# Rotary attention: queries of own tokens only, value bias on TensorE, stacked queries in two banks, and warming matmuls placed otherwise at two norms

## The chip, the cores and the metric

The kernel runs on all 8 cores of one Trainium2 chip, with the same program on each and other data. The time is that of the slowest core in device microseconds: 253.49 us is the median of three runs of the kernel before (252.67 to 253.5). The trace is one profiled execution on core 1, the slowest; rows of other cores are named as such.

## What is computed

Four sequences of 512 tokens, 256 features, float32, go through two layers. Each layer is an attention and a mixture of experts, both with a layer norm ahead and a residual:

```python
x = x + L0_attn(_layernorm(x), ...)   # gated linear attention, 8 heads
x = x + L0_ffn(_layernorm(x), ...)    # 8 experts, all computed, weighted by token
x = x + L1_attn(_layernorm(x), ...)   # rotary softmax attention
x = x + L1_ffn(_layernorm(x), ...)    # 16 experts and a shared one
```

The change is in the third line (and in the warming at the second):

```python
xn = rms_norm(x, rms_w)
q = (xn @ wq + bq).reshape(B, S, 16, 16)     # k with wk, bk
v = (xn @ wv + bv).reshape(B, S, 16, 16)
q, k = apply_rope(q), apply_rope(k)
scores = einsum('bshd,bthd->bhst', q, k) / 4 # causal, softmax over t
out = einsum('bhst,bthd->bshd', probs, v)
return out @ wo + bo + residual
```

## The kernel before

**Sharing.** Two cores work on one sequence. Both compute layer 0 and the keys and values of layer 1 for all 512 tokens (four tiles of 128). From the queries of the rotary attention on, each core has two tiles of its own (`OWN`): tiles 0 and 3, or 1 and 2. All cores run one program, so what differs between them is data: tables with zeros for tokens that aren't the core's own.

**Precision.** A float32 product is three matmuls (`mm3`, lines 68 to 72: the rows of lines 71, 72 and 73): both operands are split into a rounded high part and a low part. The high part of a weight chunk is rounded by ScalarE (line 158), the low part subtracted by GpSimd (line 164).

**Order.** Every engine has its own list of instructions, written out by hand in `build`, and waits on semaphores. GpSimd (POOL in the profile) takes, in layer 0's experts: the low parts of weight chunks up to 5; then, once the routing weights are there (`routed`), chunks 6 and 7; then `split_rotary_weights` (in `load_rotary`: round and split `l_w`, copy the selection matrix `l_sel`, round and split `l_wo`); then chunks 8 to 15. TensorE takes a chunk's gate and up products four chunks ahead of its down products: `up(8)`, then `down(3)`, and so on; `product` waits for the chunk's low part.

**Warming.** `keep_clock` (lines 75 to 80, in the rows as L80) issues matmuls that nobody reads, so that TensorE stays active while it waits. At the norm of layer 0's experts (lines 843 to 851) TensorE waits for the first half's `stats`, `var_eps` and `rstd0` with two warming matmuls after each, then turns (transposes) the first half once VectorE has written its `xhat`; after the second half's `rstd0` come one warming matmul and the second turn. VectorE's order there is: moments and roots of the first half, sum and moments of the second, xhat of the first, roots and xhat of the second. At the rotary attention's norm (lines 1379 to 1385) the counts for each half are 3, 5 and 4, and 2 after the turn.

**Rotary attention up to the first scores.** TensorE: the first half of keys (banks 2 and 3) and of one query product (bank 4), then the second halves, the other query product (bank 5), then values of four tiles (banks 0 and 6). VectorE: `angled` adds the bias and multiplies by the table of angles (line 1249), keys 512 wide and queries 512 wide, with zeros for tokens of the other core; the two query products are added (line 1261) and the slots folded to 256 columns (line 1263); high part on ScalarE, low part on VectorE (lines 1129, 1265). Then `keys_stacked(0)` and `queries_stacked(0)` on TensorE spread four heads over the partitions (lines 1409 and 1410), through banks 1 and 7. Two of the four heads' queries are masked and copied out of bank 7 by VectorE (line 1272), then the two others by ScalarE (line 1140), which waits for VectorE (`qs_dve`) because they share the bank. VectorE adds the value bias in four operations (line 1330), then takes the maxima (line 1282) of `scores(0, m)`, m = 0 to 5 (line 1433), which TensorE writes to banks 2 and 3 in turn. The second group's keys are stacked after the second score, its queries after the fourth; ScalarE copies all four heads of that group. GpSimd adds x to xhat (line 1082) once the queries' low part is there.

Of the kernel before, what the change touches and what calls it, by code (L numbers as in the profile page):

```python
# [14 lines left out]
f32 = mybir.dt.float32  # L15
# [7 lines left out]
P = 128  # L23
# [37 lines left out]
W1QA, W1KA, W1V, W1N = 0, 256, 512, 768  # L61
# [3 lines left out]
R_KC, R_KS, R_QC, R_QS, R_SUM, R_HEAD, R_ONES, R_ROW, R_N = 0, 512, 1024, 1536, 2048, 2176, 2180, 2181, 2185  # L65
# [528 lines left out]
def experts(nc, ctx, kept, tag, x, tiles, psum, con, conb, stream, first_chunk, chunks, small, n_exp, route_weights, early, rounded, ahead):  # L594
# [197 lines left out]
    def tensor(pe):  # L792
# [222 lines left out]
PARTS = tuple((t, slice(0, TQ)) for t in range(LAST)) + tuple((LAST, slice(q * P, (q + 1) * P)) for q in range(NS))  # L1015
A1_SEMS = ("x_in stats moments var_eps ln_var rstd0 chain xr xhat xsum xT_psum xT_hi xT_lo "
# [9 lines left out]
def rotary_attention(nc, ctx, kept, x, xo, psum, con, conb, s, weights, stream):  # L1026
# [5 lines left out]
    w, wo, sel, rope, cols, rows, vs, mparts, ready = weights  # L1032
# [7 lines left out]
    qa, qb, qrot = sb("qa", [P, T]), sb("qb", [P, T]), sb("qrot", [P, TQ])  # L1040
# [70 lines left out]
    def scalar(act):  # L1111
# [53 lines left out]

        k_stacked(0)
        q_stacked(0)
        k_stacked(1)
        q_stacked(1)
# [27 lines left out]
    def vector(dve, add_experts):  # L1197
# [49 lines left out]
        def angled(name, m, out, products, bias, table):  # L1247
            dve.wait_ge(s[f"{name}_psum"], m + 1)
            dve.scalar_tensor_tensor(products[m][:, :], bank(out + m), cols[:, bias + m:bias + m + 1], rope[:, table + m * T:table + (m + 1) * T],
                                     ALU.add, ALU.mult).then_inc(s[f"{name}_prod"], 1)  # L1250

        for m in range(2):
            angled("k", m, 2, (ka, kb), 2, R_KC)
        dve.wait_ge(s["k_prod"], 2)
        dve.tensor_tensor(krot[:, :], ka[:, :], kb[:, :], ALU.add).then_inc(s["k_rot"], 1)
        angled("q", 0, 4, (qa, qb), 0, R_QC)
        dve.wait_ge(s["rot_hi"], 1)
        dve.tensor_tensor(krot_lo[:, :], krot[:, :], krot_hi[:, :].bitcast(f32), ALU.subtract).then_inc(s["rot_lo"], 1)
        angled("q", 1, 4, (qa, qb), 0, R_QC)
# [612 lines left out]
```

## Time and profile before

| | us |
|---|---|
| median of 3 runs | 253.49 (252.67 to 253.5) |
| the profiled run, whole | 252.16 |
| its span on core 1, the slowest | 250.0 |
| spans of the 8 cores | 247.7 to 250.0 |
| busy: TensorE matmuls | 230.7 (92%) |
| busy: TensorE weight loads | 185.0 (74%) |
| busy: VectorE | 160.8 (64%) |
| busy: ScalarE | 126.5 (51%) |
| busy: GpSimd | 117.6 (47%) |

The profiled run is one of its own, beside the three timed ones. Times in the trace are microseconds from the span's start. In a row of a timeline stand the start, the duration, the engine (PE is TensorE, DVE VectorE, ACT ScalarE), the line, the operation, what it writes and reads, how many were merged, and in brackets how long the engine was idle before it and what released it. PEclk is the clock that TensorE was granted, as a share of 2.4 GHz; 0.5 is 1.2 GHz. Matmuls overlap, so their starts and not their durations show their pace. The stages in this trace: linear attention to 40 us, layer 0's experts to 120, rotary attention to 184, layer 1's experts to the end.

### The profile page before, as it was taken

How to read it: one execution, taken by the hardware profiler on the slowest of the kernel's cores; microseconds unless marked ns; L12 is line 12 of the kernel's file. 1: busy time of each engine (PE TensorE's matmuls, PEld its weight loads, DVE VectorE, ACT ScalarE, POOL GpSimd, SP SyncE). 2: the span in 40 equal slices, each digit the busy share in tenths (PEclk: the TensorE clock that was granted, in tenths of full speed). 3: DMA queues.
4: the chain of work that ended last, by engine and by line, in shares of the span. 5: the costliest groups of instructions: out<-in, count | busy, mean ns of one | idle time of the engine just before them, and what ended most of it. 6: DMA issues, size and time to landing. Idle time of an engine off the chain costs nothing.

```text
span 250.0 us, 4614 instructions; the slowest of 8 cores (247.7 to 250.0 us)
## 1 busy us (share of the span) xinstructions
PE 230.7 (92%) x1650; PEld 185.0 (74%) x1650; DVE 160.8 (64%) x439; ACT 126.5 (51%) x251; POOL 117.6 (47%) x137
## 2 busy tenths in 40 slices
PE   7798998699999999999899999998978989999994
PEld 2587865487788888898579445564746989999983
DVE  2779777749673635356778778883385976555572
ACT  2579863243444444425351347757624547666341
POOL 7319860200997353549400358405331259998200
PEclk9799999799999999999999999999999999999998
DMA  5889000880023242427600000000029704660001
GB/s 144 265 275 305 30 3 0 272 243 3 0 63 126 67 126 66 127 63 185 195 0 0 0 3 1 0 4 1 3 67 260 242 1 125 185 191 9 3 0 42
DMA packets 10166, 23.07 MB, mean 92 GB/s; under 512 B 2080, under 2 KB 3616, under 8 KB 10016
## 3 DMA queue, kind: packets, MB, share of 16 engines
q1 hardware_dynamic: 10144, 22.79, 30.6%
q8 instruction: 13, 0.21, 0.3%
q14 instruction: 9, 0.07, 0.1%
HBM read 22.52 MB, written 0.26 MB: 91 GB/s over the span
## 4 chain that ended last, share of the span: by engine, by line
PE 71%; DVE 16%; ACT 5%; issue 3%; DMA 2%; POOL 1%; SPq 1%; DVEq 0%; ACTq 0%
PE psum L71 17%; PE psum L73 16%; PE psum L72 16%; PE psum L80 4%; PE psum L1433 3%; DMA con<-in_con 2%; PE psum L1471 2%; PE psum L1457 2%; DVE psum L1282 2%; PE psum L527 2%; DVE x_h_lo L768 1%; PE psum L1460 1%; DVE psum L778 1%; ACT a_q_stack L1140 1%; DVE x_xhat L715 1%
## 5 line engine op out<-in xcount | busy, mean ns | idle before, releaser
L164 POOL TENSOR_TENSOR ring_lo<-ring_raw,ring_hi 128x128 fp32r<-128x128 f32 (+2 forms) x96 | 83.1, 899 | 61.5 <-ACT ring_hi L158 27.8
L71 PE MATMUL psum<-x_xT_hi,ring_hi 128*128 128x256 f32 (+1 forms) x166 | 54.6, 329 | 0.8 <-POOL ring_lo L164 0.7
L72 PE MATMUL psum<-x_xT_lo,ring_hi 128*128 128x256 f32 (+1 forms) x166 | 53.8, 324 | 0.0
L73 PE MATMUL psum<-x_xT_hi,ring_lo 128*128 128x256 f32 (+1 forms) x166 | 53.8, 324 | 0.0
L744 DVE TENSOR_TENSOR x_gat<-psum,x_sil 128x256 f32<-128x256 f32 (+1 forms) x41 | 21.6, 528 | 36.2 <-PE psum L73 35.2
L664 ACT ACTIVATE x_sil<-psum 128x256 f32<-128x256 f32 (+1 forms) x41 | 19.0, 469 | 37.7 <-PE psum L73 37.7
L158 ACT ACTIVATE ring_hi<-ring_raw 128x768 fp32r<-128x768 f32 x41 | 33.9, 846 | 6.4 <-DMA ring_raw<-in_f 6.4
L71 PEld LDWEIGHTS psum<-x_xT_hi,ring_hi 128*128 128x128 f32 x166 | 31.5, 190 | 3.6 <-POOL ring_lo L164 0.9
L73 PEld LDWEIGHTS psum<-x_xT_hi,ring_lo 128*128 128x128 f32 x166 | 31.5, 190 | 2.8
L71 PE MATMUL psum<-ring_hi,x_h_hi 128*128 128x256 f32 x114 | 32.5, 285 | 0.8 <-DVE x_h_lo L768 0.7
L72 PEld LDWEIGHTS psum<-x_xT_lo,ring_hi 128*128 128x128 f32 x166 | 31.5, 190 | 2.2
L72 PE MATMUL psum<-ring_lo,x_h_hi 128*128 128x256 f32 x114 | 31.9, 280 | 0.0
L73 PE MATMUL psum<-ring_hi,x_h_lo 128*128 128x256 f32 x114 | 31.8, 279 | 0.0
L778 DVE TENSOR_TENSOR psum<-psum,x_gat 128x256 f32<-128x256 f32 (+1 forms) x38 | 20.5, 540 | 4.8 <-PE psum L871 2.9
L685 ACT ACTIVATE x_h_hi<-psum 128x256 fp32r<-128x256 f32 (+1 forms) x38 | 18.0, 474 | 10.2 <-DVE psum L778 10.2
L71 PEld LDWEIGHTS psum<-ring_hi,x_h_hi 128*128 128x128 f32 x114 | 21.4, 188 | 2.2 <-DVE x_h_lo L768 1.4
L72 PEld LDWEIGHTS psum<-ring_lo,x_h_hi 128*128 128x128 f32 x114 | 21.4, 188 | 0.5
L768 DVE TENSOR_TENSOR x_h_lo<-psum,x_h_hi 128x256 fp32r<-128x256 f32 (+1 forms) x38 | 20.1, 529 | 2.4 <-ACT x_h_hi L685 2.0
L73 PEld LDWEIGHTS psum<-ring_hi,x_h_lo 128*128 128x128 f32 x114 | 21.4, 188 | 0.0
L80 PE MATMUL psum<-conb 128*128 128x512 bf16 x80 | 20.2, 379 | 0.8 <-DVE x L790 0.8
L1282 DVE CUSTOM_DVE_ANT_0 psum<-psum,conb 128x512 f32<-128x512 f32 (+1 forms) x32 | 17.3, 579 | 2.3 <-PE psum L1433 2.3
L1152 ACT ACTIVATE a_prob<-psum 128x512 f32<-128x512 f32 x24 | 14.3, 599 | 8.0 <-PE psum L1460 7.8
(308 smaller groups left out, 404.9 us busy)
## 6 DMA issues: line engine op xcount, KB each, us to landing
ring_raw<-in_f SPq DMA_DIRECT2D x41, 384.0 KB, 4.0
l_rope<-in_rope SPq DMA_DIRECT2D x1, 1092.5 KB, 9.8
l_w_raw<-in_w SPq DMA_DIRECT2D x1, 768.0 KB, 4.3
con<-in_con SPq DMA_DIRECT2D x1, 528.5 KB, 8.1
x<-in_x SPq DMA_DIRECT2D x2, 256.0 KB, 3.4
a_w_raw<-in_w SPq DMA_DIRECT2D x1, 512.0 KB, 7.7
l_sel_raw<-in_stack SPq DMA_DIRECT2D x1, 512.0 KB, 5.9
l_wo_raw<-in_wo SPq DMA_DIRECT2D x1, 512.0 KB, 7.4
```

What stands on the lines that cost most here:

```text
L71: pe.matmul(out, w_hi, x_hi, start=first, stop=False, skip_group_check=True)
L72: pe.matmul(out, w_hi, x_lo, start=False, stop=False, skip_group_check=True)
L73: return pe.matmul(out, w_lo, x_hi, start=False, stop=last, skip_group_check=True)
L80: pe.matmul(unread, left, right, start=True, stop=True, skip_group_check=True)
L158: act.activation(self.of(c).hi[:, :], self.of(c).raw[:, :], ACT.Copy).then_inc(self.s["high"], 1)
L164: last = pool.tensor_tensor(self.of(c).lo[:, part], self.of(c).raw[:, part], self.of(c).hi[:, part].bitcast(f32), ALU.subtract)
L664: act.activation(sil[c % DEEP][:, :], gate_at(c), ACT.Silu).then_inc(s["silu"], 1)
L685: act.activation(h_hi[c % HB][:, :], h_of(c), ACT.Copy).then_inc(s["h_hi"], 1)
L744: dve.tensor_tensor(gat[c % NG][:, :], up_at(c), sil[c % DEEP][:, :], ALU.mult).then_inc(s["gated"], 1)
L768: dve.tensor_tensor(h_lo[c % HB][:, :], h_of(c), h_hi[c % HB][:, :].bitcast(f32), ALU.subtract).then_inc(s["h_lo"], 1)
L778: dve.tensor_tensor(h_of(c), weights, gat[c % NG][:, :], ALU.mult).then_inc(s["scaled"], 1)
L1282: last = dve.tensor_tensor_reduce(score, score, later, 1.0, -BIG, ALU.add, ALU.max, mx[:, slot, h:h + 1])
```

## The change

- **Queries.** The query weights are stored once for each pairing of tiles (`W1Q`), the copy of the other pairing zero, so that two accumulated products over two tiles each (`TILE_STEP` takes tiles 0 and 3, or 1 and 2) give 256 columns of own queries. The tables, the products and their sum are 256 wide, and the fold is gone. `l_w` has 1024 columns by k instead of 768, the rotary table 1673 instead of 2185.
- **Order of products.** Keys of both halves, then queries, then values of tiles 0 and 1; those of tile 2 after the stacked queries, those of tile 3 after the second score.
- **Value bias.** Two matmuls of one row (ones times the bias's high and low parts) open each tile's accumulation; GpSimd prepares their operands at the end of `split_rotary_weights`. ScalarE copies the values out instead of VectorE.
- **Stacked queries.** The first group's are written to bank 3 for ScalarE and to bank 7 for VectorE; VectorE's two operations become one.
- **Warming.** At the norm of layer 0's experts, two warming matmuls after each of the second half's `stats` and `var_eps`, ahead of the first turn. At the rotary norm 3, 4 and 3 for the first half, 3, 4 and 1 for the second. Most warming before the first scores is gone.

```diff
-W1QA, W1KA, W1V, W1N = 0, 256, 512, 768
+W1Q, W1KA, W1V, W1N = (0, 256), 512, 768, 1024
...
-        for f in range(2):
-            for step in ("stats", "var_eps", "rstd0"):
-                pe.wait_ge(s[step], f + 1)
-                if f == 0 or not by_half:
-                    keep_clock(pe, bank(5), *spare)
-            if f == 1 and by_half:
-                keep_clock(pe, bank(5), *spare, 1)
-            transposed(f)
+        steps = [(step, f, 2) for f in range(2) for step in ("stats", "var_eps", "rstd0")]
+        for step, f, times in steps[:5] if by_half else steps[:3]:
+            pe.wait_ge(s[step], f + 1)
+            keep_clock(pe, bank(5), *spare, times)
+        transposed(0)
+        for step, f, times in (("rstd0", 1, 1),) if by_half else steps[3:]:
+            pe.wait_ge(s[step], f + 1)
+            keep_clock(pe, bank(5), *spare, times)
+        transposed(1)
...
-            if t == 0:
-                act.wait_ge(s["qs_dve"], 1)
             for hh in range(on_act(t)):
-                last = act.activation(q_stack[t % 3][:, hh, :], q_bank(t)[:, 0:TQ], ACT.Copy, scale=head(hh))
+                last = act.activation(q_stack[t % 3][:, hh, :], (bank(3) if t == 0 else q_bank(t))[:, 0:TQ], ACT.Copy, scale=head(hh))
...
+        def values(m):
+            act.wait_ge(s["v_psum"], m + 1)
+            act.activation(vs[:, 2 * m:2 * m + 2, :, 0:DH1], v_bank(m).rearrange("p (i h v) -> p i h v", i=2, h=H1), ACT.Copy).then_inc(s["v_sb"], 1)
+
+        act.wait_ge(ready["pad"], 1)
         k_stacked(0)
         q_stacked(0)
+        values(0)
         k_stacked(1)
+        values(1)
         q_stacked(1)
...
-        step(dve.tensor_tensor(qa[:, :], qa[:, :], qb[:, :], ALU.add))
-        by_slot = qa[:, :].rearrange("p (s j t) -> p s j t", s=NS, j=per_slot)
-        dve.tensor_tensor(qrot[:, :].rearrange("p (s t) -> p s t", s=NS), by_slot[:, :, 0, :], by_slot[:, :, 1, :], ALU.add).then_inc(s["q_rot"], 1)
+        dve.tensor_tensor(qrot[:, :], qa[:, :], qb[:, :], ALU.add).then_inc(s["q_rot"], 1)
...
-            for hh in range(on_act(t), HPT):
-                last = dve.tensor_scalar(q_stack[t % 3][:, hh, :], q_bank(t)[:, 0:TQ], head(hh), None, ALU.mult)
-            last.then_inc(s["qs_dve"], 1)
+            heads = HPT - on_act(t)
+            dve.tensor_tensor(q_stack[t % 3][:, on_act(t):, :], q_bank(t)[:, 0:TQ].unsqueeze(1).broadcast_to([P, heads, TQ]),
+                              rope[:, R_HEAD + on_act(t):R_HEAD + HPT].unsqueeze(2).broadcast_to([P, heads, TQ]), ALU.mult).then_inc(s["qs_dve"], 1)
...
-            for step, times in (("stats", 3), ("var_eps", 5), ("rstd0", 4)):
+            for step, times in (("stats", 3), ("var_eps", 4), ("rstd0", 3 - 2 * f)):
...
-        project(bank(4), W1QA, of(0))
         pe.wait_ge(s["xT_lo"], 2)
         for m in range(2):
             project(bank(2 + m), W1KA + m * P, of(1)).then_inc(s["k_psum"], 1)
-        project(bank(4), W1QA, of(1)).then_inc(s["q_psum"], 1)
-        project(bank(5), W1QA + P, slice(0, T)).then_inc(s["q_psum"], 1)
...
+        for m in range(2):
+            for o, tiles in enumerate(TILE_STEP):
+                for k in range(KC):
+                    col = W1Q[o] + m * P
+                    last = mm3(pe, bank(4 + m)[:, 0:TQ], w.hi[:, k, col:col + P], w.lo[:, k, col:col + P], own_hi[k][:, tiles, :], own_lo[k][:, tiles, :],
+                               (o, k) == (0, 0), (o, k) == (len(OWN) - 1, KC - 1))
+            last.then_inc(s["q_psum"], 1)
+
+        def values(i):
+            out, tt = v_bank(i // 2)[:, (i % 2) * D:(i % 2 + 1) * D], slice(i * P, (i + 1) * P)
+            pe.matmul(out, ones[:, :], bv_hi[:, :], start=True, stop=False, skip_group_check=True)
+            pe.matmul(out, ones[:, :], bv_lo[:, :], start=False, stop=False, skip_group_check=True)
...
+            if t == 0:
+                stacked(t, 0, qrot_hi, qrot_lo, TQ, bank(3))
             stacked(t, 0, qrot_hi, qrot_lo, TQ).then_inc(s["qs_psum"], 1)
...
+        pe.wait_ge(ready["bv"], 1)
+        values(0)
+        values(1)
         pe.wait_ge(ready["sel"], 1)
         pe.wait_ge(s["rot_lo"], 1)
-        keep_clock(pe, bank(3), *spare, 4)
+        keys_stacked(0)
+        keep_clock(pe, bank(2), *spare, 1)
         pe.wait_ge(s["rot_lo"], 2)
-        keys_stacked(0)
         queries_stacked(0)
-        keep_clock(pe, bank(3), *spare, 3)
-        pe.wait_ge(s["ks"], 1)
-        keep_clock(pe, bank(3), *spare, 3)
-        pe.wait_ge(s["qs_dve"], 1)
-        keep_clock(pe, bank(3), *spare, 2)
+        values(2)
         for m in range(NU):
             scores(0, m)
-            if m >= 1:
+            if m == 1:
+                values(3)
+                keys_stacked(1)
+            elif m >= 2:
                 keep_clock(pe, bank(4), *spare, 2)
-            if m == 1:
-                keys_stacked(1)
...
+        pool.wait_ge(s["small"], 48)
+        pool.tensor_copy(ones[:, :], con[0:1, C_TRI:C_TRI + P])
+        pool.tensor_copy(bv_hi[:, :], rows[0:1, 0:D]).then_inc(s["bv_hi"], 1)
+        pool.wait_ge(s["bv_hi"], 1)
+        pool.tensor_tensor(bv_lo[:, :], rows[0:1, 0:D], bv_hi[:, :].bitcast(f32), ALU.subtract).then_inc(s["bv"], 1)
```

## Rows read from the trace of the kernel before

**Rows 1.** The spans of the cores: the slowest and one that kept its clock.
```profile
core 1: 250.0 us, clock 0.983
...
core 3: 248.4 us, clock 0.997
```

**Rows 2.** Core 1 by stretch: columns start:end, us, busy by engine, granted clock, DMA.
```profile
60.00:118.00 58.00, 57.89 (x341) 50.14 (x339) 31.82 (x56) 25.76 (x41) 36.10 (x33) 1.00 0.30 86
```

**Rows 3.** The timeline of TensorE at the layer 0 expert norm, core 1.
```profile
42.43 1.47 PE L80 MATMUL psum<-conb 128*128 128x512 bf16 x6
...
45.76 0.66 PE L825 MATMUL psum<-con,x_xhat 128*128 128x128 f32 x4 [1.86 <-DVE x_xhat L715]
...
51.57 1.05 PE L839 MATMUL psum<-con,x_lgT 16*128 16x8 f32 x8
```

**Rows 4.** The same stretch of TensorE on core 3.
```profile
41.82 1.47 PE L80 MATMUL psum<-conb 128*128 128x512 bf16 x6
...
49.78 1.05 PE L839 MATMUL psum<-con,x_lgT 16*128 16x8 f32 x8
```

**Rows 5.** Core 1 by stretch, columns as in rows 2: the end of that norm.
```profile
45.00:50.00 5.00, 3.88 (x19) 2.96 (x20) 3.61 (x12) 1.61 (x4) 1.82 (x1) 0.71 0.93 326
```

**Rows 6.** The timeline of GpSimd (POOL), core 1, layer 0 experts.
```profile
65.68 1.47 POOL L115 CAST l_w_hi<-l_w_raw 128x1536 fp32r<-128x1536 f32 x1
67.23 3.52 POOL L117 TENSOR_TENSOR l_w_lo<-l_w_raw,l_w_hi 128x1536 fp32r<-128x1536 f32 x1
...
76.02 1.86 POOL L164 TENSOR_TENSOR ring_lo<-ring_raw,ring_hi 128x768 fp32r<-128x768 f32 x1
```

**Rows 7.** The timeline of TensorE, core 1: first matmul of chunk 8.
```profile
78.36 0.39 PE L71 MATMUL psum<-x_xT_hi,ring_hi 128*128 128x512 f32 x1
```

**Rows 8.** Groups of GpSimd's instructions by shape: count, busy us, mean ns, idle before.
```profile
L164 POOL TENSOR_TENSOR ring_lo<-ring_raw,ring_hi 128x256 fp32r<-128x256 f32 x15 | 10.8, 755 | 1.4 <-ACT ring_hi L158 1.2
...
L115 POOL CAST a_wr_hi<-a_wr_raw 128x128 fp32r<-128x128 f32 x1 | 0.3, 291 | 0.4 <-DMA a_cols<-in_cols 0.4
...
L1864 POOL MEMSET const-float32-0.0<- 128x1 f32 x1 | 0.1, 98 | 0.2 <-issue 0.2
```

**Rows 9.** The timeline of VectorE, core 1, from norm to rotary angles.
```profile
126.57 0.73 DVE L1222 TENSOR_SCALAR a_xr<-x,a_mv,a_roots 128x256 f32<-128x256 f32 x2
...
129.47 0.88 DVE L1228 SCALAR_TENSOR_TENSOR a_xT_lo<-psum,l_cols,a_xT_hi 128x256 fp32r<-128x256 f32 x2 [0.73 <-ACT a_xT_hi L1122]
...
131.85 0.75 DVE L1249 SCALAR_TENSOR_TENSOR a_ka<-psum,l_cols,l_rope 128x512 f32<-128x512 f32 x1 [0.86 <-PE psum L73]
...
136.12 0.69 DVE L1261 TENSOR_TENSOR a_qa<-a_qa,a_qb 128x512 f32<-128x512 f32 x1
...
137.76 0.43 DVE L1265 TENSOR_TENSOR a_qrot_lo<-a_qrot,a_qrot_hi 128x256 fp32r<-128x256 f32 x1 [0.48 <-ACT a_qrot_hi L1129]
```

**Rows 10.** The timeline of TensorE, core 1: second turn, values first and last.
```profile
127.96 0.60 PE L1371 MATMUL psum<-con,a_xr 128*128 128x128 f32 x4
...
134.46 0.28 PE L71 MATMUL psum<-l_w_hi,a_xT_hi 128*128 128x256 f32 x1
...
137.21 0.28 PE L73 MATMUL psum<-l_w_hi,a_xT_lo 128*128 128x256 f32 x1
```

**Rows 11.** The timeline of ScalarE, core 1: stacked queries of head groups 0 and 1.
```profile
140.22 0.84 ACT L1140 ACTIVATE a_q_stack<-psum,l_rope 128x256 fp32r<-128x256 f32 x2 [0.52 <-DVE a_q_stack L1272]
...
144.38 1.57 ACT L1140 ACTIVATE a_q_stack<-psum,l_rope 128x256 fp32r<-128x256 f32 x4 [0.90 <-PE psum L1410]
```

**Rows 12.** The timeline of TensorE, core 1: first scores, and the third.
```profile
141.11 0.73 PE L1433 MATMUL psum<-a_k_stack,a_q_stack 128*128 128x512 f32 x2
...
142.60 0.39 PE L1433 MATMUL psum<-a_k_stack,a_q_stack 128*128 128x512 f32 x1
```

**Rows 13.** GpSimd's add and VectorE's value bias beside it, core 1.
```profile
138.32 2.37 POOL L1082 TENSOR_TENSOR a_xhat<-a_xhat,x 128x1024 f32<-128x1024 f32 x1 [16.28 <-DVE a_qrot_lo L1265]
...
140.04 1.41 DVE L1330 TENSOR_TENSOR l_vs<-psum,l_rows 128x256 f32<-128x256 f32 x4
```

More of the change, by code:

```diff
@@ L1015 @@
 PARTS = tuple((t, slice(0, TQ)) for t in range(LAST)) + tuple((LAST, slice(q * P, (q + 1) * P)) for q in range(NS))
+TILE_STEP = tuple(slice(a, b + 1, b - a) for a, b in OWN)
 A1_SEMS = ("x_in stats moments var_eps ln_var rstd0 chain xr xhat xsum xT_psum xT_hi xT_lo "
@@ L1030, in sb @@
         return ctx.enter_context(nc.sbuf_tensor(f"a1_{name}", shape, dt))
-    w, wo, sel, rope, cols, rows, vs, mparts, ready = weights
+    w, wo, sel, rope, cols, rows, (ones, bv_hi, bv_lo), vs, mparts, ready = weights
     st, mv = sb("st", [P, NT, 6]), sb("mv", [P, NT, 2])
@@ L1325, in vector @@
         q_stacked(0)
-        dve.wait_ge(ready["pad"], 1)
-        for m in range(2):
-            dve.wait_ge(s["v_psum"], m + 1)
-            for i in range(2):
-                last = dve.tensor_tensor(vs[:, 2 * m + i, :, 0:DH1], v_bank(m)[:, i * D:(i + 1) * D].rearrange("p (h v) -> p h v", h=H1),
-                                         rows[:, 0:D].rearrange("p (h v) -> p h v", h=H1), ALU.add)
-        last.then_inc(s["v_sb"], 1)
         for m in range(NU):
@@ L1394, in tensor, with stacked @@
             project(bank(2 + m), W1KA + m * P, of(1)).then_inc(s["k_psum"], 1)
-        project(bank(4), W1QA, of(1)).then_inc(s["q_psum"], 1)
-        project(bank(5), W1QA + P, slice(0, T)).then_inc(s["q_psum"], 1)
-        for i in range(NT):
+        own_hi, own_lo = ([xT[:, k, :].rearrange("p (i t) -> p i t", t=P) for k in range(KC)] for xT in (xT_hi, xT_lo))
+        for m in range(2):
[9 more added lines that the diff above has]
+            pe.matmul(out, ones[:, :], bv_lo[:, :], start=False, stop=False, skip_group_check=True)
             for k in range(KC):
-                tt = slice(i * P, (i + 1) * P)
-                last = mm3(pe, v_bank(i // 2)[:, (i % 2) * D:(i % 2 + 1) * D], xT_hi[:, k, tt], xT_lo[:, k, tt],
-                           w.hi[:, k, W1V:W1V + D], w.lo[:, k, W1V:W1V + D], k == 0, k == KC - 1)
+                last = mm3(pe, out, xT_hi[:, k, tt], xT_lo[:, k, tt], w.hi[:, k, W1V:W1V + D], w.lo[:, k, W1V:W1V + D], False, k == KC - 1)
             if i % 2:
                 last.then_inc(s["v_psum"], 1)
-        def stacked(t, which, hi, lo, n):
+        def stacked(t, which, hi, lo, n, out=None):
             at = (t * 2 + which) * 2 * P
-            out = stacks if which else q_bank(t)
+            out = out if out is not None else stacks if which else q_bank(t)
             pe.matmul(out[:, 0:n], sel[:, at:at + P], hi[:, :], start=True, stop=False, skip_group_check=True)
@@ L1607, in pads @@
         pool.memset(vs[:, :, :, DH1:DH1 + 1], 1.0).then_inc(s["pad"], 1)
-    return (w, wo, sel, rope, cols, rows, vs, mparts, s), sync, gpsimd, pads
+    return (w, wo, sel, rope, cols, rows, (ones, bv_hi, bv_lo), vs, mparts, s), sync, gpsimd, pads
 def build(nc, dram, out):
@@ L1850 @@
     q, k = a["L1_attn_wq"], a["L1_attn_wk"]
-    host["w1"] = by_rows(np.concatenate([even(q), odd(q), even(k), odd(k), a["L1_attn_wv"]], 1))
+    queries = np.concatenate([even(q), odd(q)], 1)
+    w1 = [by_rows(np.concatenate([queries if own == tiles else np.zeros_like(queries) for own in OWN] + [even(k), odd(k), a["L1_attn_wv"]], 1))
+          for tiles in OWN]
     bq, bk, rw = a["L1_attn_bq"], a["L1_attn_bk"], a["L1_attn_rms_w"]
@@ L1860 @@
     for core in range(NCORES):
-        own = dict(host, **of_core[core % shares])
+        own = dict(host, **of_core[core % shares], w1=w1[core % shares])
         own["x"] = a["L0_attn_x"][core // shares]
```

27 lines of the change are left out of this document (14 added, 13 removed).

## The prediction

> **What bounds the kernel now.** I read the spans of the cores first: the kernel's time is that of its slowest core. Core 1 takes 250.0 us, core 3 248.4, and the means of their granted clocks differ too [rows 1]. The profiled run as a whole took 252.16 us, 0.5% under the median of 253.49 and just under the lowest of the three timed runs. I work out a difference on core 1, and put it on the median.
>
> The windows by stretch come next. From 60 to 118 us, in the layer 0 experts, TensorE is busy for 57.89 of 58 us at full clock [rows 2]: whatever makes it wait there is added to the end. From 120 to 149 us, in the rotary attention, the chain of waits hops between VectorE, ScalarE and TensorE, and much of TensorE's business is warming matmuls. There an earlier operand is worth its whole time, if nothing else is late next.
>
> **The warming before the layer 0 expert norm's turns.** Core 1 warms with six matmuls at 42.43, idles for 1.86 us, turns the first half at 45.76 and folds the logits at 51.57, 9.14 us after the warming [rows 3]. Core 3, with the same program, needs 49.78 - 41.82 = 7.96 us [rows 4]. In between core 1's granted clock is 0.71 of 2.4 GHz over 5 us [rows 5], so part of it was passed at 1.2 GHz, after that idle time. The change issues four more warming matmuls inside it, after `stats` and `var_eps` of the second half. Each costs some 1.47/6 = 0.25 us, in all 1 us, which fits in the 1.86. VectorE computes both those steps before it writes the first half's xhat, so waiting for them delays no turn. If the clock holds, core 1 gains 9.14 - 7.96 = 1.2 us, and core 3 nothing. I take -1.2; its ends are 0 and -1.2. The layer 1 norm keeps its order and counts.
>
> **The wider weights, on GpSimd's queue.** The query weights stand twice now, once for each pairing of tiles, one copy zero: 2048 columns by partition are rounded and split instead of 1536. TensorE streams the same number of columns (24 matmuls of 256 columns instead of 12 of 256 and 6 of 512), at no cost I can see. But GpSimd does the split between the low parts of chunks 7 and 8. The cast takes 1.47 us and the subtraction 3.52 [rows 6]; a third more of both is 1.66 us. Behind them three one-partition operations prepare ones and bias: a copy of 128 elements, one of 256, and a subtraction of 256 that waits for the copy. No row has one partition. By elements per partition they are 0.29, about 0.40 (between 0.29 and the 1.47 of 1536) and 0.75 us [rows 8], 1.45 in all; the lowest any can cost is the 0.10 of a one-element memset, 0.3 in all. I take 1.45, since the nearest rows by shape are those, and 0.1 off for overlapping starts: 3.0 us in all, 1.9 at the low end.
>
> The low part of chunk 8 runs directly behind this work, from 76.02 to 77.88 [rows 6]. TensorE's first matmul of chunk 8 is at 78.36 [rows 7]: 0.5 us of cover. So TensorE will wait 3.0 - 0.5 = 2.5 us (1.4 at the low end), in the stretch that has no gaps [rows 2], with the down products of chunk 3 queued behind it. Both ends of this sum start from the same routing weights, so a faster norm does not widen the cover. Later chunks are covered again: GpSimd needs 1.86 us for each, and TensorE's 12 matmuls of 512 and 12 of 256 columns take 12 x 0.24 + 12 x 0.12 = 4.3. The transfers are issued in the same order on SyncE's queue; the weights grow by 256 KB and the rotary table shrinks by 256, and GpSimd takes the weights up at 65.68 [rows 6], long after that burst. I take +2.5.
>
> **The rotary attention up to the first scores.** Fewer warming matmuls stand before the second turn: it starts at 127.96 [rows 10], while xr was ready at 126.57 + 0.73 = 127.30 [rows 9]. So it starts 0.6 us earlier, and the low part of the second half of xT, which ends at 129.47 + 0.88 = 130.35 [rows 9], ends at 129.75. Now the second half of the keys follows the first directly, no query between: it starts at 129.8 instead of 130.7, and the key product on VectorE at 130.95 instead of 131.85 [rows 9], -0.9. From there the query path loses the folding of 512 columns to 256, 0.69 us at 136.12, and half the width of the last product, 0.74 to 0.43. The low part of the rotated queries, 137.76 to 138.19, ends 0.9 + 0.7 + 0.3 = 1.9 us earlier, at 136.3.
>
> TensorE then comes last. The value matmuls follow each other by (137.21 - 134.46)/23 = 0.12 us [rows 10]. From 129.8 it has 12 key, 24 query and 16 value matmuls, the one-row ones among them, 52 x 0.12 = 6.2 us, to 136.0; then two of 512 columns, one warming and four of 256 columns, 1.2 us, so the stacked queries are there at 137.3. For the one-row matmuls no row stands; by columns they cost 0.12 us each, at the low end nothing (1.0 us less for eight). The Trainium skill, "TensorE: Matmul & The Clock Gate", table "Why this matters for your kernels", says that a single matmul on few rows takes as long as a full one; by that the sum stays what it is.
>
> ScalarE used to begin its two stacked queries at 140.22, once VectorE had left their bank, and ended at 141.06; the scores began at 141.11 [rows 11, 12]. With two banks both engines read at once: ScalarE from 137.35 to 138.2, VectorE's one wide operation of about 0.7 us inside that. The scores begin at 138.25: -2.9 us. The four bias additions of VectorE, 1.41 us from 140.04 [rows 13], lay beside ScalarE's wait, so removing them gives nothing by itself.
>
> Part is given back. Before, the third score followed the first by 1.49 us [rows 12]. Now eight value matmuls, 0.96 us, stand where two warming ones were, about 0.45, and the switch of operands costs about 0.1: 0.6 us later. The second maxima hide only some of that, and the second head group's queries on ScalarE, 3.27 us after the first scores before [rows 11, 12], come at 3.9. ScalarE's two value evictions, of 512 elements and so about 0.8 us each like its pair of 256 [rows 11], lie one while the first scores are made and one before these queries arrive. Net: -2.9 + 0.6 = -2.2 to -2.3; I take -2.2, with ends of -1.2 and -2.9.
>
> **The sum.** Core 1: -1.2 + 2.5 - 2.2 = -0.9 us, from 250.0 to 249.1. A core whose clock held, like core 3, has 2.5 - 2.2 = +0.3, 248.7, so core 1 stays the slowest. On the median: 253.49 - 0.9 = 252.6 us, 0.4% faster. About 0.5%, 1.3 us, is what a measurement of this kernel can tell from no change.
>
> **The rivals.**
> A, slower than before: TensorE's clock falls in the new wait for chunk 8. For it: its clock fell on core 1 after 1.86 us of idle [rows 3, 5], and here 2.5 us come; eight cores give it eight chances. Against it: on core 3 it held through the same idle, and here matmuls stand wall to wall on both sides. The row of 0.71 is (1 - 0.71)/0.5 x 5 = 2.9 us at half rate; in a stretch without gaps half of this, 1.5 us, is lost. It decides once wait and lost clock together pass 1.2 + 2.2 = 3.4 us: 2.5 + 1.5 = 4.0, so +0.6, 254.1 us. The same page of the Trainium skill, section "HAM oscillation", describes this: a kernel that waits between its bursts of matmuls starts each again at the low clock. The trace agrees in rows 3 and 5 and disagrees in row 4.
> B, the wait is short or hidden: the one-partition operations cost 0.3 us, or GpSimd's extra third less than in proportion. The wait is then 1.4 us, 251.5; with none at all it is 250.1. Against it: rows 6, where time follows width. Middle 250.9.
> C, VectorE's wide operation for the stacked queries is held behind GpSimd's 2.37 us add [rows 13], which now begins at 136.3 and ends at 138.7. The operation would end at 139.4, 1.15 us after the time above: -0.9 + 1.15 = +0.25, 253.7 us. Against it: the bias additions, with one operand in PSUM as here, ran beside that add at 1.41/4 = 0.35 us each [rows 13]. The Trainium skill, "SBUF — State Buffer", on the engine ports, says that the two engines lock each other out where VectorE reads two operands from SBUF; by that rule C doesn't happen, as one operand is in PSUM. The trace agrees.
> D, the warming doesn't do what it is placed for and the clock falls at the norm all the same: -2.2 + 2.5 = +0.3, 253.8 us.
>
> **How the numbers follow.** Forecast 0.42, A 0.20, B 0.22, C 0.06, D 0.10. The forecast's own range, 251.5 to 253.4, takes in -2.9 for the rotary part and a wait of 2.0 to 2.8. B and a quarter of the forecast are faster by over 0.5%, under 252.2: 0.34. A third of A, and some of C and D, together with what I haven't thought of, are slower by over 0.5%, above 254.8: 0.15. The rest, 0.51, is within 0.5%. The range leaves out the bottom of B and the top of A: 250.6 to 254.9.
>
> **What would show each step.** A wait of TensorE for `ring_lo` of about 2.5 us near 77 us, with `l_w_lo` near 4.7 us on GpSimd: the wait holds; under 1 us, B. A granted clock of 1.00 from 45 to 50 us on every core: the warming holds; below on the slowest, D. A clock below 1 within 5 us after that wait: A. From the second half's `x` sum to the first scores about 2.9 us less, and about 2.2 less up to ScalarE's second stacked queries: the rotary part holds. If the span falls by over 2 us, the wait was mis-sized; if the rotary stretch gains under 1 us, a new wait took its place, and VectorE's idle before its maxima would name it.

## The result and the profile after

The changed kernel takes 254.31 us (median of 8 runs, 253.85 to 254.93), beside 253.42 for the kernel before on the same chip (median of 8, 252.16 to 253.56). The means of these runs, 254.30 and 253.07, have a ratio of 1.0048, with a 95% interval of 1.0027 to 1.0069. It is slower, by 0.9 us in the medians and 1.2 in the means, where 0.9 us faster was forecast. In experiments 1 to 4 and 9 to 11 the cores of one die (cores 0 to 3 or 4 to 7) ran at a lowered clock in both kernels, so whole times there are those of the other die: the slowest of its four cores, median over the runs, each beside the kernel before on the same die and chip.

The profiled execution took 254.7 us, above the median; that of before, 252.16, was the lowest of its kernel, so the two traces lie 2.5 us apart. The spans of the cores, where the slowest is now core 3:

```profile
core 0: 250.9 us, clock 0.992
core 1: 250.1 us, clock 0.993
...
core 3: 252.5 us, clock 0.986
```

Core 1 is where it was (250.0 in [rows 1]), core 3 is 4.1 us longer. The mean of the eight went from 248.8 to 250.9. So some cores pay something that core 1 does not.

**The wait that the wider weights bring.** GpSimd's timeline on core 3 answers to [rows 6]:

```profile
65.42 1.91 POOL L115 CAST l_w_hi<-l_w_raw 128x2048 fp32r<-128x2048 f32 x1
67.41 4.63 POOL L117 TENSOR_TENSOR l_w_lo<-l_w_raw,l_w_hi 128x2048 fp32r<-128x2048 f32 x1
...
77.30 0.28 POOL L1613 CAST l_ones<-con 1x128 fp32r<-1x128 f32 x1
77.53 0.39 POOL L1614 CAST l_bv_hi<-l_rows 1x256 fp32r<-1x256 f32 x1
78.00 0.71 POOL L1616 TENSOR_TENSOR l_bv_lo<-l_rows,l_bv_hi 1x256 fp32r<-1x256 f32 x1
78.68 3.58 POOL L164 TENSOR_TENSOR ring_lo<-ring_raw,ring_hi 128x768 fp32r<-128x768 f32 x2
```

The cast went from 1.47 to 1.91 us, the subtraction from 3.52 to 4.63. One partition costs as much as 128: a cast of 128 elements takes 0.28 and a subtraction of 256 takes 0.71, beside 0.29 and 0.75 over 128 partitions in [rows 8]; the cast of 256 takes 0.39. The low parts of chunks 8 and 9 stand behind all of it. TensorE on core 3, the last down product of the chunk ahead and then chunk 8:

```profile
78.00 0.27 PE L73 MATMUL psum<-ring_hi,x_h_lo 128*128 128x256 f32 x1
80.53 0.50 PE L71 MATMUL psum<-x_xT_hi,ring_hi 128*128 128x512 f32 x1 [2.25 <-POOL ring_lo L164]
80.86 0.40 PE L72 MATMUL psum<-x_xT_lo,ring_hi 128*128 128x512 f32 x1
81.11 0.40 PE L73 MATMUL psum<-x_xT_hi,ring_lo 128*128 128x512 f32 x1
```

The wait is 2.23 to 2.26 us on all eight cores. It delays a little more than it is long. In a stretch without gaps the next matmul starts 0.12 us behind one of 256 columns; here it starts 80.53 - 78.00 = 2.53 later, so 2.41 are lost, and the second follows after 0.33 instead of 0.23. From the logits to VectorE's first sum of x, core 1 took 120.36 - 51.57 = 68.79 us before and takes 121.73 - 50.41 = 71.32 now: the wait costs **2.53 us**.

**The clock behind the wait.** The same stretch on a core that keeps its clock and on the one that ends last (columns as in [rows 2]):

```profile
core 1: us, PE busy (x) PEld busy (x) DVE busy (x) ACT busy (x) POOL busy (x), PEclk, DMA share, GB/s
45.00:50.00 5.00, 4.34 (x31) 2.97 (x30) 3.61 (x12) 1.84 (x5) 1.83 (x1) 1.00 0.87 224
80.00:85.00 5.00, 5.00 (x29) 4.33 (x28) 1.99 (x3) 1.82 (x3) 3.14 (x2) 1.00 0.02 8
60.00:118.00 58.00, 55.66 (x326) 48.06 (x324) 30.13 (x49) 24.93 (x40) 37.48 (x33) 1.00 0.28 83
```

```profile
core 3: us, PE busy (x) PEld busy (x) DVE busy (x) ACT busy (x) POOL busy (x), PEclk, DMA share, GB/s
10.00:15.00 5.00, 4.62 (x24) 4.44 (x25) 3.25 (x9) 2.14 (x5) 3.21 (x4) 0.66 0.80 249
...
80.00:85.00 5.00, 4.47 (x13) 3.52 (x14) 0.00 (x0) 1.82 (x3) 2.78 (x3) 0.67 0.13 53
```

In 80 to 85 us the granted clock is 0.67 on core 3 and 1.00 on core 1. It is below 1 there on cores 0, 2, 3, 4, 5 and 6, and 1.00 on 1 and 7. From the first matmul of chunk 8 to VectorE's first sum, cores 1 and 7 take 42.12 us, core 3 takes 124.18 - 80.53 = 43.65, cores 0, 2 and 4 43.5 to 43.65: the lost clock costs **1.53 us**. The other low window of core 3, 10 to 15 us, lies in the layer 0 attention and is no part of the change: four of eight cores have it in this execution and four, core 1 among them, in that of before. It put core 3's norm 1.5 us later than in [rows 4].

**The norm.** TensorE on core 1, answering to [rows 3]:

```profile
42.45 1.47 PE L80 MATMUL psum<-conb 128*128 128x512 bf16 x6
44.65 1.09 PE L80 MATMUL psum<-conb 128*128 128x512 bf16 x4 [0.73 <-DVE x_st L697]
45.77 0.66 PE L825 MATMUL psum<-con,x_xhat 128*128 128x128 f32 x4
46.26 0.38 PE L80 MATMUL psum<-conb 128*128 128x512 bf16 x1
...
50.41 1.05 PE L839 MATMUL psum<-con,x_lgT 16*128 16x8 f32 x8
```

The 1.86 us of idle time in one piece are 0.73 now, the turn is where it was, and the logits come 7.96 us after the warming instead of 9.14, so 1.18 us sooner. The clock is 1.00 from 45 to 50 us on every core, where cores 0, 1 and 5 had 0.68 to 0.73.

**The rotary attention.** These durations run from VectorE's first sum of x to the first score, from that to the third, and from the sum to the first turned maxima and the first key product. The rows are core 1; the other cores agree within 0.11 us before and 0.06 after. The forecast's 2.2 us, made for the second stacked queries, stands under the turned maxima.

```
                              first score   third score   turned maxima   key product
before                           20.75        +1.49          26.95          28.20
after                            19.06        +2.26          26.04          27.28
forecast                         17.85        +2.09          24.75
```

The first score gains 1.7 us of the 2.9 forecast, and the maxima 0.9 of 2.2. From that first sum to the end of the span the mean core went from 129.46 to 128.33, **1.13 us** less; 0.2 of it comes behind the key product, and what gives it stays open.

VectorE's own path came as forecast. The low part of the rotated queries, core 1:

```profile
137.22 0.43 DVE L1270 TENSOR_TENSOR a_qrot_lo<-a_qrot,a_qrot_hi 128x256 fp32r<-128x256 f32 x1 [0.48 <-ACT a_qrot_hi L1131]
```

It ends 137.65 - 121.73 = 15.92 us after the sum of x, where it ended 138.19 - 120.36 = 17.83 after: 1.9 us less, the figure of the forecast. What is missing was lost on TensorE.

The value tiles between the queries and the stacked keys, TensorE on core 1:

```profile
135.47 0.28 PE L73 MATMUL psum<-a_xT_hi,l_w_lo 128*128 128x256 f32 x1
135.69 0.38 PE L1404 MATMUL psum<-l_bv_hi,l_ones 1*128 1x256 f32 x1
135.91 0.28 PE L1405 MATMUL psum<-l_bv_lo,l_ones 1*128 1x256 f32 x1
136.11 0.39 PE L71 MATMUL psum<-l_w_hi,a_xT_hi 128*128 128x256 f32 x1
136.34 0.28 PE L72 MATMUL psum<-l_w_lo,a_xT_hi 128*128 128x256 f32 x1
136.46 0.28 PE L73 MATMUL psum<-l_w_hi,a_xT_lo 128*128 128x256 f32 x1
...
137.03 0.38 PE L1404 MATMUL psum<-l_bv_hi,l_ones 1*128 1x256 f32 x1
...
140.67 0.28 PE L73 MATMUL psum<-l_w_hi,a_xT_lo 128*128 128x256 f32 x1
140.79 0.63 PE L1441 MATMUL psum<-a_k_stack,a_q_stack 128*128 128x512 f32 x2
```

A tile is 137.03 - 135.69 = 1.34 us, not 8 x 0.12 = 0.96. The four steps around the one-row matmuls are 0.22, 0.22, 0.20 and 0.23; the others are 0.12. TensorE's weight loads (PEld) show where these steps differ:

```profile
135.36 0.19 PEld L73 LDWEIGHTS psum<-a_xT_hi,l_w_lo 128*128 128x128 f32 x1
135.68 0.18 PEld L1404 LDWEIGHTS psum<-l_bv_hi,l_ones 1*128 1x128 f32 x1
135.79 0.18 PEld L1405 LDWEIGHTS psum<-l_bv_lo,l_ones 1*128 1x128 f32 x1
136.11 0.19 PEld L71 LDWEIGHTS psum<-l_w_hi,a_xT_hi 128*128 128x128 f32 x1
136.22 0.19 PEld L72 LDWEIGHTS psum<-l_w_lo,a_xT_hi 128*128 128x128 f32 x1
```

In the even stream a load of 128 rows begins 0.11 us ahead of its own matmul: 135.36 for the matmul at 135.47. The first one-row load begins at 135.68, with its own matmul, and so does the first full load behind the pair, at 136.11. The second one-row load, behind another of one row, begins 0.12 ahead again: 135.79 for the matmul at 135.91. So the loads are late where the number of rows changes, and the matmul behind such a late load is spaced wider too. The load itself is no longer or shorter (0.18 and 0.19). So says the Trainium skill, "TensorE: Matmul & The Clock Gate", section "LDWEIGHTS (loading the stationary operand)": its time goes by columns, not by rows. The trace agrees, 0.18 beside 0.19; what differs is where the load starts.

Two engines lie around the first score. VectorE's wide operation and ScalarE, core 1:

```profile
139.65 0.69 DVE L1277 TENSOR_TENSOR a_q_stack<-psum,l_rope 128x512 fp32r<-128x512 f32 x1 [2.00 <-PE psum L1416]
```

```profile
139.65 0.84 ACT L1140 ACTIVATE a_q_stack<-psum,l_rope 128x256 fp32r<-128x256 f32 x2
140.38 0.60 ACT L1168 ACTIVATE l_vs<-psum 128x512 f32<-128x512 f32 x1
```

Both begin at the same time from their two banks, and end by 140.49. VectorE's operation isn't held by GpSimd's add (137.78 to 140.16). TensorE starts the scores at 140.79 with no idle time ahead of them, right behind the third value tile: the last thing the scores wait for is TensorE's own queue.

**The sum from these rows.** The mean core: the norm gives 3/8 x 1.18 = 0.44, the wait costs 2.53, the clock 6/8 x 1.53 = 1.15, the rest gives 1.13. That is +2.1 us, and the means differ by 250.9 - 248.8 = 2.1. A core that lost its clock at the norm before and loses it at the wait now has -1.18 + 2.53 + 1.53 - 1.13 = +1.8; the medians of the timed runs differ by 0.9 on this chip and, in the eleventh experiment, by 2.25 on another.

### The profile page after: what moved, and what is told of

The parts are those of the page before. It is cut to its first block, busy times and chain, and to the rows that moved or that the text cites. A ratio compares the mean times of both kernels' runs of the same rounds, so it can differ in the third digit from the quotient of the medians.

```text
span 252.5 us, 4611 instructions; the slowest of 8 cores (250.1 to 252.5 us)
## 1 busy us (share of the span) xinstructions
PE 231.0 (91%) x1651; PEld 185.2 (73%) x1651; DVE 157.9 (63%) x431; ACT 127.0 (50%) x253; POOL 120.3 (48%) x140
## 4 chain that ended last, share of the span: by engine, by line
PE 58%; DVE 22%; POOL 8%; ACT 5%; issue 3%; DMA 2%; DVEq 0%; ACTq 0%
PE psum L71 14%; PE psum L72 13%; PE psum L73 13%; POOL ring_lo L164 3%; PE psum L1441 2%; PE psum L1479 2%; PE psum L1465 2%; DVE psum L1287 2%; POOL l_w_lo L117 2%; DMA x<-in_x 2%; PE psum L527 2%; PE psum L80 2%; DVE x_h_lo L768 1%; DVE x_gat L744 1%; PE psum L1468 1%
## 5 line engine op out<-in xcount | busy, mean ns | idle before, releaser
L664 ACT ACTIVATE x_sil<-psum 128x256 f32<-128x256 f32 (+1 forms) x41 | 18.9, 467 | 43.5 <-PE psum L73 43.5
L80 PE MATMUL psum<-conb 128*128 128x512 bf16 x65 | 16.8, 379 | 1.5 <-DVE x L790 0.8
```

What stands on the lines that cost most here:

```text
L80: pe.matmul(unread, left, right, start=True, stop=True, skip_group_check=True)
L664: act.activation(sil[c % DEEP][:, :], gate_at(c), ACT.Silu).then_inc(s["silu"], 1)
```

## The experiments

Theory S (the split): GpSimd's longer work ahead of chunk 8 makes TensorE wait, and the clock falls behind that wait; together they cost some 4 us. Theory R: the rotary part gains only half, because of the one-row matmuls and of the value tile between the scores. Rival: what the cores lost is in the rotary stretch or in the new warming, and the wait is harmless.

The whole times are medians of 6 to 11 runs, and single runs of one kernel lie 1 to 3 us apart. Experiments 5 to 8 have one run each (the sixth two), so only durations in their traces are compared.

**1 and 2: the wait taken away, and the wait kept but filled with warming.**

```diff
@@ e1_low_first: changed kernel, GpSimd
+        chunk_low(RING)
         pool.wait_ge(s["wo_in"], 16)
         wo.split(pool, s["wo_hi"], 1, s["wo"])
+        chunk_low(RING + 1)
         pool.wait_ge(s["small"], 48)
...
@@ e2_wait_warmed: changed kernel, TensorE, ahead of the up products
+            if by_half and c + ahead == RING:
+                pe.wait_ge(s["silu"], c + ahead - DEEP + 1)
+                keep_clock(pe, gate_at(c + ahead), *spare, 9)
```

> The changed kernel with two low parts moved on GpSimd's queue: chunk 8's before the split of l_wo, chunk 9's before the three bias operations. Theory (the wait for chunk 8 and the clock's fall behind it cost the change its gain): TensorE's wait of 2.25 us is gone, the granted clock is 1.00 from 75 to 90 us on every core, and the time falls by 2.2 us for the wait and by some 1.5 us for the clock on the slowest core, from 254.3 to 250.6 us, 0.989 of the kernel before. Rival (the loss lies in the rotary part): the wait goes, but the time stays above 253 us, at 1.00 or more.

> The changed kernel with nine warming matmuls inside the wait for chunk 8, on a bank that its product overwrites. Theory (the clock's fall is a cost of its own, next to the wait): the product still starts when the low part is there, but the granted clock stays at 1.00 behind it on every core, and the time falls by about 1.5 us, to 252.8 us, 0.997 of before. Rival (the wait alone costs; the fall is hidden or falls on cores that aren't the slowest): 254.3 us, 1.005.

The kernel before has 249.80 us on the die compared (median of 11 runs). Without the wait it is 248.00, -1.8 us: no idle time ahead of chunk 8, and a granted clock of 1.00 from 75 to 90 us on all cores. With the wait warmed it is 250.60, +0.8: chunk 8 comes as late, with 0.30 us of idle time left of 2.25, and the clock stays at 1.00 on all cores. Core 0 of the first, then chunk 8 on core 0 of the second:

```profile
80.00:85.00 5.00, 5.00 (x30) 4.32 (x29) 2.67 (x5) 1.94 (x3) 3.00 (x3) 1.00 0.28 80
```

```profile
78.49 0.50 PE L71 MATMUL psum<-x_xT_hi,ring_hi 128*128 128x512 f32 x1 [0.30 <-POOL ring_lo L164]
```

The difference of the two, 2.6 us, is the wait alone, beside 2.53 from the trace. Against the kernel before both do worse than expected: 0.993 instead of 0.989, and 1.003 instead of 0.997. Both expectations started from the +0.9 us of the first measurement, and on the die compared in the eleventh experiment the changed kernel costs 2.25. What is left in the first kernel is the gain of the norm and of the rotary part, 0.85 + 1.13 = 2.0 us from experiment 3 and the trace, beside the 1.8 measured. Against the changed kernel, measured on another chip, it is 2.25 + 1.8 = 4.05 us ahead, where 3.7 was expected, and the second 2.25 - 0.8 = 1.45, where 1.5 was.

**3 and 4: the norm alone, and GpSimd's extra work alone, both on the kernel before.**

```diff
@@ e3_norm_warming: kernel before, first norm of the experts as in the change
+        steps = [(step, f, 2) for f in range(2) for step in ("stats", "var_eps", "rstd0")]
+        for step, f, times in steps[:5] if by_half else steps[:3]:
...
@@ e4_split_alone: kernel before, 256 more columns of zeros, and the three operations
-W1QA, W1KA, W1V, W1N = 0, 256, 512, 768
+W1QA, W1KA, W1V, W1N = 0, 256, 512, 1024
...
+        pool.tensor_copy(ones[:, :], con[0:1, C_TRI:C_TRI + P])
+        pool.tensor_copy(bv_hi[:, :], rows[0:1, 0:D]).then_inc(s["bv_hi"], 1)
...
```

> The kernel before with the new warming at the norm of the layer 0 experts alone. Theory: the clock is 1.00 from 45 to 50 us on all eight cores; the slowest core, which fell there before, gains 1.2 us: 252.3 us, 0.996 of before. Rival (cores that lost the clock at the start and kept it at the norm are as slow): under 0.4 us, 0.999 or more.

> The kernel before with GpSimd's new work alone: l_w is 1024 columns by k wide (the last 256 zero and unused), and the three one-partition operations stand behind the split of l_wo; TensorE, VectorE and ScalarE do what they did. Theory: TensorE waits 2.25 us for chunk 8 and the clock falls behind it on some core: 253.4 + 2.2 + 1.0 = 256.6 us, 1.013. Rival (the wait needs the other edits): no wait over 0.5 us, 253.4 us, 1.000.

The norm alone gives 248.95, -0.85 us, with 1.00 from 45 to 50 us on all eight cores. GpSimd's work alone gives 253.90, +4.1 where +3.2 was expected: 2.53 for the wait and 1.5 for the clock, which fell on all four cores of that die, to 0.66, 0.68, 0.70 and 0.74 over 80 to 85 us. Core 0 of it:

```profile
80.00:85.00 5.00, 4.58 (x14) 3.62 (x15) 0.00 (x0) 1.81 (x3) 2.74 (x3) 0.66 0.10 41
```

The rival falls: nothing of the rotary part and no new warming is in this kernel, and the loss is there whole.

**5 to 8: the rotary part, each on top of the first experiment.**

```diff
@@ e5_bias_full_rows: identity and a bias of 128 rows in place of ones and one row
-        pool.tensor_copy(ones[:, :], con[0:1, C_TRI:C_TRI + P])
-        pool.tensor_copy(bv_hi[:, :], rows[0:1, 0:D]).then_inc(s["bv_hi"], 1)
+        pool.tensor_copy(ones[:, :], con[:, C_ID:C_ID + P])
+        pool.tensor_copy(bv_hi[:, :], rows[:, 0:D]).then_inc(s["bv_hi"], 1)
...
@@ e6_no_bias: leaves the value bias out of the result
-            pe.matmul(out, ones[:, :], bv_hi[:, :], start=True, stop=False, skip_group_check=True)
-            pe.matmul(out, ones[:, :], bv_lo[:, :], start=False, stop=False, skip_group_check=True)
...
@@ e7_one_bank: ScalarE waits and reads the common bank, TensorE writes it once
+            if t == 0:
+                act.wait_ge(s["qs_dve"], 1)
...
-                stacked(t, 0, qrot_hi, qrot_lo, TQ, bank(3))
...
@@ e8_values_later: TensorE, with the warming between the scores as before; values(1) of ScalarE goes behind maxima_turned(0) too
             if m == 1:
-                values(3)
                 keys_stacked(1)
...
         maxima_turned(0)
-        keep_clock(pe, bank(4), *spare, 4)
+        values(3)
```

> The version with chunk 8's and 9's low parts first, and the bias products over all 128 rows (the identity times the bias, which stands in every partition) instead of one row. Measured in the trace from VectorE's first sum of x (start of its addition) to the first score: 19.05 us in the version without this edit, to the turned maxima 26.02. Theory (it is the one-row form that slows TensorE, as its weights aren't loaded under the matmul before): a tile's eight value matmuls take 0.96 us instead of 1.34, the first score comes about 1.0 us earlier, 18.0, and the turned maxima 1.3 us earlier, 24.7. Rival (what costs is the change of operands, or any further matmul): 1.34 us by tile and 19.05 us stay.

> The same version without the bias products: the value bias is left out of the result. Theory: a tile takes 0.70 us, the first score is then bound by ScalarE's copies and comes after 17.6 us instead of 19.05, the turned maxima after 24.0 instead of 26.02. Rival (TensorE isn't what the first score waits for): 18.8 us or more.

> The same version with the first stacked queries in one bank again, ScalarE behind VectorE. Theory (two banks are worth VectorE's 0.69 us less what TensorE's value matmuls hide, 0.3 us): the first score comes after 19.4 us instead of 19.05. Rival (as predicted blind, the banks carry 0.9 us): 19.9 us.

> The same version with the values of tile 3 behind the turned maxima, in place of four warming matmuls, and the warming between the scores as before the change. Theory (those value matmuls between the second and the third score are what is given back): the third score follows the first by 1.5 us instead of 2.26, the turned maxima come after 25.25 us instead of 26.02, and the first key product after 26.7 instead of 27.27. Rival (ScalarE's value copies are what delays the second head group): 26.0 us stay.

```
                              first score   third score   turned maxima   key product
1  base of these four            19.05        +2.25          26.02          27.27
5  bias over 128 rows            18.02        +1.99          24.72          25.96
6  no bias products              17.64        +1.75          24.10          25.35
7  one bank                      19.37        +2.38          26.46          27.70
8  last value tile later         19.04        +1.38          25.13          26.69
```

The rows are means over the cores; the sixth leaves out cores 4 and 5, which ran at a granted clock of 0.81 there.

With 128 rows the same count of matmuls streams evenly. TensorE on core 1 of the fifth:

```profile
132.78 0.28 PE L73 MATMUL psum<-a_xT_hi,l_w_lo 128*128 128x256 f32 x1
132.89 0.28 PE L1404 MATMUL psum<-l_bv_hi,l_ones 128*128 128x256 f32 x1
133.01 0.28 PE L1405 MATMUL psum<-l_bv_lo,l_ones 128*128 128x256 f32 x1
133.13 0.29 PE L71 MATMUL psum<-l_w_hi,a_xT_hi 128*128 128x256 f32 x1
```

So the single row costs 1.03 us up to the first score and 1.3 up to the maxima, three and four tiles at 0.38 each with some of it hidden. Of the matmuls as such, no more than 18.02 - 17.64 = 0.4 us is on the path. The second bank is worth 0.3 to 0.45 us. The value tile between the scores takes 0.87 us of the third score and 0.9 of the maxima. Whether one row as such does it, or the step between matmuls of 1 and of 128 rows, no run here separates; the starts of the weight loads point to the step.

**9 and 10: put together.** The ninth is the eighth with the bias over 128 rows. The tenth leaves out, besides, three warming matmuls that stand ahead of the turned maxima.

```diff
@@ e10_less_warming
         scores(1, 1)
-        keep_clock(pe, bank(4), *spare, 3)
...
```

> Chunk 8's and 9's low parts first, bias products over all rows, and the values of tile 3 behind the turned maxima, together. Theory (the three causes add up): the first score comes after 18.0 us, the turned maxima after 24.1 (e5's 18.0 and the 6.1 us between the two of e8), the first key product after 25.6 instead of 27.27; on a die with an undisturbed clock the slowest core takes 3.5 us less than before, 0.986. Rival (a wait takes over, ScalarE's copies or the maxima on VectorE): the first key product comes after 26.5 us or more, and the gain stays at 2.5 us, 0.990.

> e9 without the three warming matmuls between the first scores of the second head group and the turned maxima. Theory (TensorE is still busy with them when the maxima are ready): the turned maxima come 0.5 us earlier, after 23.6 us, and the clock holds; 4.0 us less than before, 0.984. Rival (the first scores of the second group, not the warming, set the turn; or the clock falls): no change against e9.

The kernel before has 249.50 us on the die compared (median of 11). The ninth has 245.90, -3.6, a ratio of 0.986; the tenth 245.65, -3.85. Their maxima come after 24.24 and 23.65 us, so the warming left out is worth 0.6 us there, while 0.25 between the whole times is within their scatter. One of the tenth's eight runs took 362.3 us, its cores at a mean clock of 0.56 to 0.76; why is not known. Both beat the kernel before and the changed one; over all eight cores they have 252.42 and 252.45 us beside 255.75 and 255.23.

**11: the changed kernel again, on the chip of 9 and 10.**

> The changed kernel itself, beside the others on one chip. Theory: as in its own measurement the slowest core takes about 1 us longer than before or a little more (1.005), with a wait of 2.25 us for chunk 8 on all eight cores and a granted clock below 1.00 behind it on most. Rival (the 0.5% were this chip's chance): 0.997 to 1.000.

It has 251.75, +2.25 us, more than expected. The wait is 2.22 to 2.27 on the four cores, and all four lose their clock behind it: 0.66 to 0.80 in 80 to 85 us. Beside the second experiment's +0.8, from another chip, that is 1.45 us for the clock, and the trace has 1.53.

On the other die it has 253.05 beside 253.80, 0.75 us less than before, and its clock does not fall to 1.2 GHz behind the wait on any of the four cores. Core 0 of that die, first chunk 8, then the windows:

```profile
79.68 0.50 PE L71 MATMUL psum<-x_xT_hi,ring_hi 128*128 128x512 f32 x1 [1.46 <-POOL ring_lo L164]
```

```profile
60.00:65.00 5.00, 5.00 (x24) 3.78 (x23) 2.27 (x8) 1.34 (x3) 3.98 (x3) 0.81 0.01 3
80.00:85.00 5.00, 5.00 (x29) 4.29 (x28) 1.99 (x3) 1.82 (x3) 3.14 (x2) 1.00 0.17 62
```

There TensorE had run at 0.81 for some 7 us, from 58 us on, and so came later to chunk 8, which begins 29.2 us after the logits on both dies: the wait is 1.27 to 1.47 us. The clock behind it, over 80 to 85 us, is 1.00 on two cores and 0.92 and 0.93 on the others, which have 0.81 for part of it. The other die of the fourth experiment shows the same: waits of 1.40 to 1.43 us, 1.00 behind them on all four cores, and 254.50 beside 253.20, +1.3 us instead of +4.1.

**12: a shorter wait.** Only the three one-partition operations go behind chunk 8's low part; it still stands behind the wider split.

```diff
@@ e12_bias_behind
         wo.split(pool, s["wo_hi"], 1, s["wo"])
+        chunk_low(RING)
         pool.wait_ge(s["small"], 48)
...
```

> The changed kernel with only the three one-partition bias operations moved behind chunk 8's low part; the wider split stays ahead of it. Theory (the wait is GpSimd's added time less 0.5 us of cover, and the length of the wait decides on the clock): the operations took 1.42 us, so TensorE waits 0.8 us instead of 2.25, the granted clock stays 1.00 behind it on every core, and on a die with an undisturbed clock the slowest core takes 0.9 us less than before, 0.996. Rival (any wait in this stretch lets the clock fall): the clock is below 1.00 from 75 to 85 us on several cores, and the time is 0.5 us above before.

TensorE on core 3, where chunk 8 begins, and the window behind it:

```profile
78.13 0.50 PE L71 MATMUL psum<-x_xT_hi,ring_hi 128*128 128x512 f32 x1 [0.92 <-POOL ring_lo L164]
```

```profile
80.00:85.00 5.00, 5.00 (x30) 4.27 (x29) 1.99 (x3) 2.62 (x5) 3.10 (x2) 1.00 0.21 51
```

The wait is 0.91 to 0.94 us on all eight cores, and none of the eight loses its clock. From the logits to VectorE's first sum of x the cores take 70.0 us, 1.2 more than before, where the changed kernel takes 71.3 or, with the clock lost, 72.8. The time is 0.999 of that of before (0.9971 to 1.0009), where 0.996 was expected. In the traced run the granted clock is 0.81 from 200 to 250 us on all eight cores, in layer 1's experts, so this total doesn't settle the 0.996.

## Why the prediction went wrong

- **The wait: right.** 2.5 us forecast, 2.25 of idle time and 2.53 of delay measured. Cast and subtraction took 1.55 more where 1.66 stood, the one-partition operations 1.38 where 1.45. Rival B is out by the waits of all eight cores.
- **The clock behind it: the step that failed.** The sum put the lost clock at nothing and left it to rival A, at 0.20, which came true: 1.53 us on 6 of 8 cores. Its size was right, 1.5, though partly by luck: it was half of the 2.9 us at half rate that a window ending at 50 us showed at the norm, and from 45 to 52 us, where the clock is 0.76, the same reading gives 3.4. Its chance was wrong. I counted "matmuls wall to wall on both sides" against it, and that protected nothing: behind a wait of 2.2 to 2.3 us the clock fell on 6 of 8 cores here and on 8 of 8 in the fourth and eleventh experiments, though on none of the 8 cores there that waited 1.5 us or less. The row that should have set the chance was the one at the norm, where 1.86 us of idle time had taken the clock on 3 of 8 cores: a longer wait, with the time set by the slowest of eight cores, made a fall on one of them the likelier case. The Trainium skill, "TensorE: Matmul & The Clock Gate", section "HAM oscillation — how this bites in real kernels", tells that a kernel waiting between bursts starts them at the low clock; the trace agrees on core 3, 0.67 behind the wait, and disagrees on core 1, 1.00 behind the same wait.
- **The rotary term: wrong in size.** -2.2 forecast with -1.2 as the low end, -0.9 measured at the maxima and -1.13 to the end. VectorE's path gave its 1.9 us; two lines on TensorE missed. The one-row matmuls were priced by their columns at 0.12; a tile takes 1.34 us instead of 0.96, so two tiles ahead of the stacked keys and one ahead of the first score put it 3 x 0.38 = 1.1 us later by that price, and 1.03 by the fifth experiment. I had bounded them by "nothing" below, and by no dearer case above. The Trainium skill, "TensorE: Matmul & The Clock Gate", table "Why this matters for your kernels", which the prediction cites, gives a single matmul on few rows the time of a full one; the trace differs for a pair of one row among full ones, spaced 0.20 to 0.23 beside 0.12. The third value tile was not counted ahead of the first score either: I let ScalarE and VectorE end last. The giving back was 0.77 us where 0.6 stood. The prediction's own sign of this, a gain under 1 us, came at the maxima; but what took the place was TensorE's queue and no new wait of VectorE.
- **The norm: right.** -1.2 forecast, -1.18 on core 1; -0.85 by itself in the third experiment. Rival D is out.
- **VectorE's wide operation: right,** 0.69 us and not held. Rival C is out.
- **Core 1 as the slowest: no more.** The slowest, core 3, is one that lost its clock behind the wait and, like core 1 before, already in 10 to 15 us.

With the rotary part as measured and the clock held, the sum would have been -1.2 + 2.5 - 1.1 = +0.2 us, no change. The clock alone, on the forecast sum, gives +0.6. Both together give +1.7, beside the 1.8 that the rows give for the slowest core. The time itself, 254.3, was inside the range.

What stays open: from the rows the slowest core loses 1.8 us, and 0.9 and 2.25 were measured on two chips. The other timed runs have no trace by stage, and the fall in the layer 0 attention, on half of the cores, differs from run to run.

## What to carry to other kernels

When work is added to an engine that prepares operands, read who stands behind it in that queue: here the cure was the order, two prepared chunks ahead of operands that are first used some 55 and 100 us later, worth 4 us and no instruction less. A wait that opens in a stretch of dense matmuls is priced with the clock behind it, above all where the slowest of eight cores counts. A one-row matmul between full ones is priced by its spacing, not by its columns; here the same product over 128 rows, with an identity, was the cheaper one.

## What the hardware showed that I had not expected

- A one-row matmul among 128-row ones is spaced 0.22 us where 0.12 is usual, and the two full ones behind the pair 0.20 and 0.23; the first weight load of one row, and the first of 128 behind it, start with their own matmul instead of 0.11 us ahead.
- The clock fell to 1.2 GHz behind the wait for chunk 8 on 14 of the 16 cores where it was 2.22 to 2.27 us, on none of the 8 where it was 1.27 to 1.47, and on none of 8 at 0.91 to 0.94. Behind the 1.86 us at the norm it fell on 3 of 8 cores in the trace of before, and on 2 of 8 in the fourth experiment.
- A wait of 2.25 us in a dense stretch delays it by 2.53: the matmul behind it loses the overlap with its forerunner (0.16), and the next is spaced 0.33 instead of 0.23.
